# Gating the last groups' MLP units on VectorE and moving their steps closer in a transformer block on one core

**Profile.** The page is one execution under the profiler, slowest core; times in us unless marked ns, Lnnn a source line. Parts: engine busy times, 40 slices in busy tenths (PEclk is TensorE's granted clock), DMA queues, the critical chain, the costliest instruction groups (busy, mean ns, idle before and its releaser), DMA issues.

```text
span 556.8 us, 12824 instructions
## 1 busy us (share of the span) xinstructions
PE 453.0 (81%) x4994; PEld 299.7 (54%) x4994; DVE 333.2 (60%) x628; ACT 293.6 (53%) x651; POOL 232.4 (42%) x228
## 2 busy tenths in 40 slices
PE   4435698687977898998889889898889899897685
PEld 3214376564755575765566557565566565442232
DVE  2207579765765767786668776676557766433132
ACT  4042276565564656566846674766456536542432
POOL 4054163340614154455625563344514414444633
PEclk9996579988788879799999999999699999997889
DMA  3545544614444143526242524251401400000000
GB/s 101 144 149 136 155 140 136 181 40 162 125 155 150 47 133 118 162 55 192 67 134 70 181 78 156 63 166 38 144 21 39 138 3 21 2 20 1 20 19 19
DMA packets 64078, 54.03 MB, mean 97 GB/s; under 512 B 4045, under 2 KB 61843, under 8 KB 64019
## 3 DMA queue, kind: packets, MB, share of 16 engines
q1 hardware_dynamic: 63908, 53.20, 32.1%
q10 hardware_dynamic: 110, 0.02, 0.0%
HBM read 8.49 MB, written 2.11 MB: 19 GB/s over the span
## 4 chain that ended last, share of the span: by engine, by line
PE 41%; SPq 19%; DMA 10%; ACT 9%; issue 8%; POOL 7%; DVE 5%; ACTq 0%; DVEq 0%; POOLq 0%
SPq L575 15%; PE ps_o L336 7%; PE ps_g L262 6%; PE ps_g L390 5%; PE ps_b L319 5%; PE ps_a L299 5%; DMA q_st<-top_t 5%; PE ps_g L377 3%; DMA q_st<-part_q 3%; ACT probs L788 2%; POOL hid L676 2%; PE ps_g L286 2%; DVE top L946 1%; PE ps_g L348 1%; PE ps_g L351 1%
## 5 line engine op out<-in xcount | busy, mean ns | idle before, releaser
L946 DVE TENSOR_REDUCE top<-ps_a 128x4 f32<-128x512 f32 x256 | 169.2, 680 | 112.1 <-PE ps_a L299 111.4
L788 ACT ACTIVATE probs<-ps_b 128x512 f32<-128x512 f32 x256 | 150.0, 597 | 154.5 <-PE ps_b L319 153.9
L299 PE MATMUL ps_a<-k_st,q_st 73*128 73x128 bf16 x1024 | 107.9, 233 | 26.6 <-DVE top L946 8.3
L319 PE MATMUL ps_b<-q_st,k_st 75*128 75x128 bf16 x1024 | 103.9, 226 | 18.1 <-DMA q_st<-top_t 9.5
L299 PEld LDWEIGHTS ps_a<-k_st,q_st 73*128 73x128 bf16 x1024 | 72.0, 103 | 81.8 <-issue 56.2
L319 PEld LDWEIGHTS ps_b<-q_st,k_st 75*128 75x128 bf16 x1024 | 70.9, 101 | 26.5 <-DMA q_st<-top_t 10.9
L336 PE MATMUL ps_o<-probs,v_pad 128*32 128x128 f32 x2048 | 75.7, 293 | 0.0
L336 PEld LDWEIGHTS ps_o<-probs,v_pad 128*32 128x32 f32 x2048 | 56.4, 116 | 25.7 <-issue 16.1
L673 POOL TENSOR_SCALAR unit_th<-unit_th 128x512 f32<-128x512 f32 x32 | 20.2, 632 | 96.5 <-ACT unit_th L802 96.5
L262 PE MATMUL ps_g<-norm,w_t 128*128 128x512 f32 x80 | 45.2, 650 | 3.8 <-DVE hid L1022 2.1
L648 POOL TENSOR_TENSOR full_q<-full_q,swap_q 128x512 f32<-128x512 f32 x8 | 10.2, 1270 | 91.4 <-DMA swap_q<-part_q 91.4
(11 more groups left out here) (126 smaller groups left out, 648.4 us busy)
## 6 DMA issues: line engine op xcount, KB each, us to landing
q_st<-part_q SPq DMA_DIRECT2D x144, 128.0 KB
k_st<-part_k SPq DMA_DIRECT2D x144, 128.0 KB
x_in<-in_x SPq DMA_DIRECT2D x16, 256.0 KB, 4.1
s_in<-in_fside_BxSxS SPq DMA_DIRECT2D x8, 256.0 KB, 5.0
swap_q<-part_q SPq DMA_DIRECT2D x16, 128.0 KB, 2.6
upd<-part_k SPq DMA_DIRECT2D x16, 128.0 KB, 2.3
out<-t SPq DMA_DIRECT2D x8, 256.0 KB, 3.5
probs<-in_L_cond_gu_w SPq DMA_DIRECT2D x2, 256.0 KB, 3.7
```

Of the source, the lines that this page charges most:

```text
L299: mm = pe.matmul(ps_a[q % 2][:, j * S:(j + 1) * S], st[0][i][0:R_MAX, h, b * S:(b + 1) * S], st[1][i][0:R_MAX, h, b * S:(b + 1) * S], star ...
L319: mm = pe.matmul(ps_b[q % 2][:, j * S:(j + 1) * S], st[1][i][0:R_END, h, b * S:(b + 1) * S], st[0][i][0:R_END, h, b * S:(b + 1) * S], star ...
L788: act.activation(probs[:, n % 2, q * T:(q + 1) * T], ps_b[q % 2][:, :], ACT.Exp, scale=SCALE).then_inc(exp_done, 1)
L946: dve.tensor_reduce(top[:, n // 2 % 2, n % 2, QH * q:QH * (q + 1)], ps_a[q % 2][:, :].rearrange("p (h k) -> p h k", h=QH), AX.X, ALU.max). ...
```

**Timings so far.**

- median of 3 runs: 560.82 us (558.88, 560.82, 568.05)
- profiled execution, own time: 558.57 us
- its span, first to last instruction: 556.8 us
- mean granted clock of TensorE: 0.914
- busy PE / DVE / ACT / POOL: 453.0 / 333.2 / 293.6 / 232.4 us (81 / 60 / 53 / 42%)

**Computes.**

```
x = rmsnorm(tokens) * (1 + 0.1*tanh(scale)) + shift          # FiLM from the condition
tokens += merge(attention(rope(q), rope(k), v, mask)) @ out_w.T + out_b
query, src = rmsnorm(tokens), rmsnorm(seq_tokens)
update = (merge(attention(cq, ck, cv, mask)) @ mha_out_w.T + mha_out_b) * any_valid
gate = sigmoid(concat(tokens, update) @ gate_w.T + gate_b)
tokens += gate * update
g, val = split(rmsnorm(tokens) @ gu_w.T + gu_b)              # 512 hidden features each
return tokens + (silu(g) * val) @ down_w.T + down_b
```

**Modification.**

`BANKS` goes from 3 to 7: the two `ps_a` and the two `ps_b` banks join the pool, with an `until` of 242 and 258 and, at first use, a wait for the last maxima or the last exponentials. `post(g, step)` replaces the fixed distances: for groups 5 and 6, and more for group 7, the steps behind the cross attention stand closer; group 4 keeps its own. `mlp(g)` places a gate and a value unit every two steps from 28, 23, 23 and 18 behind `after(g)` for groups 4 to 7. For groups 4 to 7 the gating of a unit moves from POOL to VectorE: ScalarE writes the tanh into one of two tiles in turn (`unit_th` and a token tile that is free by then) and half of the biased unit into `hid`, and VectorE computes (tanh + 1) * hid in one instruction, then the product with the value unit as before. The tanh of unit j waits only for the multiply of unit j - 2. For groups 5 to 7 `residual2` moves to VectorE too, in two instructions in place of three.

By these rules group 7 has mo at t=262, gate product 265, tanh 266, residual 267, square 268, sums 269, mean 270, root 271, factors 272, normalized tile 273, units 274 to 281, down halves 283 and 284. Group 6 has its units at 263 to 270 and down halves at 272 and 273; group 5 units at 247 to 254 and down halves at 256 and 257; group 4 units at 236 to 243 and down halves at 245 and 246.

```diff
@@ -40,7 +40,7 @@
 POS = {one: p for p, one in enumerate(ORDER)}
 LEAD = 4
 SETS = 3
-BANKS = 3
+BANKS = 7
 
 FIRST, LAST = -3 * 16, (PHASES + 3) * 16
 
@@ -66,8 +66,17 @@
     if g < 4:
         at = ((28, 33, 41, 47), (32, 35, 43, 51), (33, 37, 45, 52), (55, 56))
     else:
-        at = ((28, 31, 33, 36), (29, 32, 35, 37), (32, 35, 37, 40), (40, 41))
+        m = {4: 28, 5: 23, 6: 23, 7: 18}[g]
+        at = ((m, m + 2, m + 4, m + 6), (m + 1, m + 3, m + 5, m + 7), (m + 2, m + 4, m + 6, m + 8), (m + 9, m + 10))
     return tuple(tuple(after(g) + k for k in one) for one in at)
+
+
+def post(g, step):
+
+    early, late, last = {"mo": (7, 7, 6), "update": (8, 8, 7), "gate": (13, 10, 9), "tanh": (14, 11, 10),
+                         "residual": (15, 12, 11), "square": (18, 13, 12), "sums": (20, 15, 13),
+                         "mean": (21, 16, 14), "root": (22, 17, 15), "turn": (24, 20, 16), "normed": (25, 21, 17)}[step]
+    return after(g) + (early if g < 5 else late if g < 7 else last)
 
 
 W_Q, W_K, W_V, W_OUT, W_FILM, W_CQ, W_CK, W_CV, W_MO, W_GATE, W_GU, W_DOWN = 0, 1, 2, 3, 4, 6, 7, 8, 9, 10, 12, 20
@@ -141,6 +150,8 @@
         upd = sb("upd", [D, T])
         gate_th = sb("gate_th", [D, T])
         unit_th = sb("unit_th", [D, T])
+
+        last_th = [unit_th, turned_in[0]]
         swap_to = [sb("swap_q", [D, T]), upd]
         hid = sb("hid", [D, 4, T])
 
@@ -165,7 +176,8 @@
         ps_a = [bank("ps_a0"), bank("ps_a1")]
         ps_b = [bank("ps_b0"), bank("ps_b1")]
         ps_o = bank("ps_o")
-        ps_g = [bank(f"ps_g{k}") for k in range(BANKS)]
+
+        ps_g = [bank(f"ps_g{k}") for k in range(BANKS - 4)] + ps_a + ps_b
 
         ident_in, tables_in, cond_in, mask_loaded, heads_in, early_in, late_in, v_bias_in = (
             sem("ident_in"), sem("tables_in"), sem("cond_in"), sem("mask_loaded"), sem("heads_in"), sem("early_in"),
@@ -234,7 +246,7 @@
 
             return 7, 8, 9, 10
 
-        mean_order = sorted([(c_prep(g), "ss2", g) for g in range(G)] + [(after(g) + 21, "ss3", g) for g in range(G)])
+        mean_order = sorted([(c_prep(g), "ss2", g) for g in range(G)] + [(post(g, "mean"), "ss3", g) for g in range(G)])
 
         def mean_rank(key):
             return [one[1:] for one in mean_order].index(key) + 1
@@ -246,11 +258,14 @@
         @block.tensor
         def _(pe):
             fills, left, until = [0] * BANKS, [0] * BANKS, [FIRST] * BANKS
+            until[3:] = [4 * (UNITS - LEAD) + 2] * 2 + [4 * UNITS + 2] * 2
 
             def take(key, t, held, readers=1):
 
                 k = until.index(min(until))
                 wait(pe, emptied[k], left[k])
+                if fills[k] == 0 and k >= 3:
+                    pe.wait_ge((max_done, exp_done)[(k - 3) // 2], NQ * UNITS)
                 fills[k] += 1
                 left[k] += readers
                 until[k] = max(until[k], t) + held
@@ -472,15 +487,15 @@
                     if t == c_prep(g) + 8:
                         taken(pe, ("r2", g))
                         dense(("cq", g), t, 2, w_t[:, W_CQ, :], norm2[:, :])
-                    if t == after(g) + 7:
+                    if t == post(g, "mo"):
                         pe.wait_ge(att_set, 2 * POS[CROSS, g] + 2)
                         dense(("mo", g), t, 2, w_t[:, W_MO, :], att_c[:, :])
-                    if t == after(g) + 13:
+                    if t == post(g, "gate"):
                         gate_product(g, t)
-                    if t == after(g) + 20:
+                    if t == post(g, "sums"):
                         pe.wait_ge(sq3_set, g + 1)
                         column_means(("ss3", g), t, gate_th[:, :])
-                    if t == after(g) + 24:
+                    if t == post(g, "turn"):
                         turn_factors(("r3", g), t, r3, root3_set, g)
                     for j in range(4):
                         if t == gates[j]:
@@ -562,7 +577,7 @@
             def swap(r, g):
                 sp.wait_ge(sin_set[r], g + 1)
                 if r == 1:
-                    wait(sp, gate_mul, sum(after(e) + 15 < s_prep(g) + 9 for e in range(G)))
+                    wait(sp, gate_mul, sum(post(e, "residual") < s_prep(g) + 9 for e in range(G)))
                 for two in range(2):
                     sp.dma_start(swap_to[r][64 * two:64 * two + 64, :], sined[r][64 - 64 * two:128 - 64 * two, :]
                                  ).then_inc(swapped[r], 16)
@@ -703,12 +718,12 @@
                         take_hi(0, cp_at)
                     if t == c_prep(g) + 14:
                         take_mid(0, cp_at)
-                    if t == after(g) + 15:
+                    if g < 5 and t == post(g, "residual"):
                         residual2(g)
-                    if t == after(g) + 22:
+                    if t == post(g, "root"):
                         root(g, 1)
                     for j in range(4):
-                        if t == mlp(g)[0][j] + 2:
+                        if g < 4 and t == mlp(g)[0][j] + 2:
                             gated_unit(g, j)
 
         @block.scalar
@@ -796,12 +811,18 @@
             def gated_unit(g, j):
 
                 to = full_in(act, ("g", g, j))
-                wait(act, g_mul, 4 * g + j)
+                if g < 4:
+                    th, scale, bias = unit_th, 1.0, late[:, L_GUB + j:L_GUB + j + 1]
+                    wait(act, g_mul, 4 * g + j)
+                else:
+                    th, scale, bias = last_th[j % 2], 0.5, half_g_b[:, j:j + 1]
+                    wait(act, g_mul, 4 * g + j - (j > 0))
+                    full_in(act, ("v", POS[SELF, 7]))
                 if g and j == 0:
                     full_in(act, ("down", g - 1))
-                act.activation(unit_th[:, :], to[:, :], ACT.Tanh, scale=0.5, bias=half_g_b[:, j:j + 1]
+                act.activation(th[:, :], to[:, :], ACT.Tanh, scale=0.5, bias=half_g_b[:, j:j + 1]
                                ).then_inc(taken_sem(("g", g, j)), 1)
-                act.activation(hid[:, j, :], to[:, :], ACT.Identity, bias=late[:, L_GUB + j:L_GUB + j + 1]
+                act.activation(hid[:, j, :], to[:, :], ACT.Identity, scale=scale, bias=bias
                                ).then_inc(taken_sem(("g", g, j)), 1)
 
             def keep_y(g):
@@ -884,9 +905,9 @@
                         keep_hi(0, cp_at)
                     if t == c_prep(g) + 13:
                         keep_mid(0, cp_at)
-                    if t == after(g) + 14:
+                    if t == post(g, "tanh"):
                         gate(g)
-                    if t == after(g) + 18:
+                    if t == post(g, "square"):
                         square3(g)
                     for j in range(4):
                         if t == mlp(g)[0][j] + 1:
@@ -1016,7 +1037,22 @@
                 dve.scalar_tensor_tensor(by_batch(upd[:, :]), by_batch(src[:, :]), late[:, L_MOB:L_MOB + 1], keep,
                                          ALU.add, ALU.mult).then_inc(taken_sem(("mo", g)), 1)
 
+            def residual2(g):
+
+                taken(dve, ("gate", g))
+                dve.scalar_tensor_tensor(gate_th[:, :], gate_th[:, :], 1.0, upd[:, :], ALU.add, ALU.mult
+                                         ).then_inc(gate_mul, 1)
+                dve.wait_ge(gate_mul, g + 1)
+                wait(dve, stored[g % 2], 16 * (g // 2))
+                dve.scalar_tensor_tensor(t2[g % 2][:, :], gate_th[:, :], 0.5, t1[g % 4][:, :], ALU.mult, ALU.add
+                                         ).then_inc(t2_set, 1)
+
             def hidden(g, j):
+                if g >= 4:
+
+                    taken(dve, ("g", g, j))
+                    dve.scalar_tensor_tensor(hid[:, j, :], last_th[j % 2][:, :], 1.0, hid[:, j, :], ALU.add, ALU.mult
+                                             ).then_inc(g_mul, 1)
                 src = full_in(dve, ("val", g, j))
                 dve.wait_ge(g_mul, 4 * g + j + 1)
                 dve.scalar_tensor_tensor(hid[:, j, :], src[:, :], late[:, L_GUB + 4 + j:L_GUB + 5 + j],
@@ -1096,11 +1132,13 @@
                         mean_of(("ss2", g), ms2)
                     if t == c_prep(g) + 4:
                         normed2(g)
-                    if t == after(g) + 8:
+                    if t == post(g, "update"):
                         update(g)
-                    if t == after(g) + 21:
+                    if g >= 5 and t == post(g, "residual"):
+                        residual2(g)
+                    if t == post(g, "mean"):
                         mean_of(("ss3", g), ms3)
-                    if t == after(g) + 25:
+                    if t == post(g, "normed"):
                         normed3(g)
                     for j in range(4):
                         if t == mlp(g)[2][j]:
```

**After the run.** The edit saved 3.1% of the run time.

The changed kernel takes 542.8 us (median of 4 runs, 540.62 to 552.41) against 559.88 (median of 4, 558.88 to 568.05): a ratio of 0.9685, 95% interval 0.9636 to 0.9733. The profiled execution took 540.62, its span 538.8. The forecast was 542, its span 538.7. Some executions run some per cent slower (552.41 is one, and so are the profiled ones of e4 and e12); medians take them in, ratios leave them out.

The account below looks back on a forecast made before the run. TensorE was taken to bound the kernel up to W, a chain of waits after it. W at 506.2 plus 32.5 gave a 538.7 span, plus 1.8 around it 540.5, in median terms 542 us against 560.8; range 535 to 550.

Parts of the forecast that it names:

- The tail: From W to the span's end: walked to 31.8 us, taken as 32.5 with handovers, against 57.1 before.
- The shift: Steps of groups 5 and 6 moved ahead of W add 6.5 us of PE work there; no gain claimed.
- W: End of the last product with the values (t=258): 499.7 us before, forecast at 506.2.
- The stalls ahead of W: PE's pauses from t=240 to W: sum set equal to before's 3.6 us, with stalls of 1.8 and 0.5 foreseen.
- the later bound: Bound on the stalls ahead of W: as much again as before's 3.6 us, so W 3.6 later.
- A: As rival: stalls ahead of W recovered, 538 us, chance 0.10. As point: first scores of the last attention (t=224).
- The unknown multiply: VectorE's gating multiply with both tiles in SBUF, 128x512: no measured row, taken at 0.74 us, worst 1.27.
- The shared port: VectorE with two SBUF inputs and POOL exclude each other; group 7's root or unit (6,3) up to 1.02 us late.
- B: Rival: closer steps push back, in-order waits replace bank waits, four at 1.8 us each: 549; chance 0.16.
- C: Rival: a pause before group 7's mo or sums drops TensorE's clock, 2.9 us a drop: 545 to 548; chance 0.13.
- D: Rival: clock falls at t=240 and stays low over 56 us of PE work, in whole 598 us; chance 0.03.

Follow-up runs that it names:

- e4: The changed kernel with the steps of the kernel before, gating and residual on VectorE and seven banks kept; 544.5 us, ratio 0.9667 to before.
- e12: The changed kernel with 44 needless POOL instructions reading SBUF through nearly all of the tail; 547.5 us, ratio 0.9732 to before.
- e1: The changed kernel with group 5's second residual in a tile of its own, not waiting for group 3's store; 540.3 us, ratio 0.9693 to before.
- e8: e1 with the two maxima banks eligible from step 240 in place of 242; 540.9 us, ratio 0.9621 to before.
- e9: The changed kernel run again unaltered, on one chip with e10 to e12; 543.5 us, ratio 0.9738 to before.
- e10: The kernel of e8 run again, on the chip of e9; 535.2 us, ratio 0.9573 to before.
- e3: The changed kernel with gating of groups 4 to 7 on POOL again, with one tanh tile; 550.7 us, ratio 0.9795 to before.
- e11: The kernel of e8 with the steps of the kernel before, on the chip of e9; 540.5 us, ratio 0.9702 to before.
- e7: The changed kernel with the second residual of groups 5 to 7 on POOL again; 541.3 us, ratio 0.9624 to before.
- e6: The kernel before with the pool of seven banks alone; 552.8 us, ratio 0.9825 to before.

**Why the prediction was right, step by step.**

**The tail** was walked to 32.5 and took 32.2, in five executions of this order (changed, e1, e8, e9, e10). Its reasons hold: units 1.72 apart, set by PE (the chain above), one pause of 1.14 before group 7's output product where 1.3 was walked, clock at 1.00. e3 shows that the gating is what the old beat hung on.

**The shift** of 6.5 us ahead of W: e11 and e10 differ in the order alone, ran at 1.00 and have no pause over 0.9 there. PE's busy time goes from 50.84 to 57.34, which is the 6.5; the stretch goes from 52.4 to 58.0, 5.6, since e10 pauses less. The sentence that the gain is not there is borne out by e4.

**The stalls ahead of W** are the step that failed. Two of the three that the trace shows were foreseen, gate unit (4,0) with 0.5 (0.46) and gate unit (4,2) with 1.8 (1.66, and 1.83 in e1). The third was not: "the residual waits for a tanh of t=235", and "SP only sees outputs ready earlier", left out that group 5's residual waits for SP's store of group 3, which is issued at t=237 behind a transfer of the maxima, a step after the residual is now due. It is written in `residual2` as the wait on `stored`; at t=239 it had been free of charge. e1 prices it at 1.7 to 2.0 us at equal clock. The stalls so came to more than the 3.6 that I had set (0.46 + 0.55 + 1.40 + 1.66 = 4.1, and some 1.6 given away at half speed from 473.8 to 477.2), inside the later bound. A to W was 8.3 longer than before, not 6.5: 6.3 of work at full clock, 0.5 more of pauses, 1.6 of low clock. That W was met (506.6 for 506.2) is partly luck: A came 1.45 us earlier than in the profile before, and the low clock behind A happened to be in both.

**The unknown multiply** was taken at 0.74 and took 0.69. **The shared port** shows in one place of the changed kernel, as the Trainium skill's rule in "SBUF — State Buffer", section "Who interferes with whom", had it: POOL's root of group 7 took 1.38 beside a gating multiply, and 1.01 with none beside it. POOL's timeline:

```profile
504.38 1.01 POOL L658 TENSOR_TENSOR f<-f 128x4 f32<-128x4 f32 x1 [28.93 <-DVE f L1016]
519.33 1.38 POOL L658 TENSOR_TENSOR f<-f 128x4 f32<-128x4 f32 x1 [13.95 <-DVE f L1016]
```

and VectorE's, at the second of these:

```profile
519.16 0.69 DVE L1054 SCALAR_TENSOR_TENSOR hid<-turned_in,hid 128x512 f32<-128x512 f32 x1
```

The root ends 0.86 behind the multiply; its 0.37 more are off the path, and less than the 1.02 that the prediction allowed. e12 shows the block under full load, and that it costs the tail 0.4 us there and not the 2.0.

**The rivals.** A, the stalls recovered, gave 538 as its time; it is what e10 does by two small edits (535.2). B came true in one piece, the store's wait, where four were priced. C and D did not occur in the tail; ahead of W the clock was low behind A and behind the stalls. D's 56 us of work does not come out of its rows: 27.9 and the 6.5 ahead of W and 26 behind it are 60, so that D in whole would have given 602; nothing else hangs on it.

**What I held of the parts afterwards** was worse than the sum. I credited the order with half of the gain and the banks with little. The single edits say, at equal clock: gating 9.0 us alone, banks 6.0 alone, both with the residual 17.3 of the 18, the order under 1 as delivered and 3.9 with its two waits removed. The order alone on the kernel before was not run.

**What to carry to other kernels.**

When a step is moved earlier in an order written by hand, go through every wait that it carries, the stores of the tile that it writes among them, and compare each with the step at which that one is now issued; a wait that never showed is no proof that it is free. Where one engine's work fills the stretch ahead, moving work there is a shift of the same size, and what gains is removing the pauses: here a tile and a bank of two steps earlier made the difference between a reordering worth under 1 us and one worth 3.9. To compare variants whose early part wanders, cut the profile at a point where the code begins to differ, and look at the granted clock behind the cut before calling a difference of 2 us the work of an edit. And when an engine is loaded to see whether it disturbs another, see what of its own work stands behind the load.

**What the runs showed of the hardware.**

The granted clock fell to 0.50, the lower of TensorE's two levels, behind some pauses of PE and not behind others as long. At A it fell behind waits of 1.31 (e7), 1.60 (changed) and 1.88 us (before) and not behind 1.51 (e6) or 1.12 (e10). Between 466 and 474 it fell among pauses of 0.55, 1.40 and 1.66 in the changed kernel, and stayed at 1.00 among 1.08, 0.59 and 1.95 in e3. In these runs the length of the pauses alone does not say whether it falls; the low stretches ahead of W lasted some 3.5 to 7 us.

POOL and VectorE hold each other up in both directions when both read SBUF and VectorE has two inputs there: the second does not finish its 512 columns until some 0.5 us behind the end of the first, whichever engine that is (e12: 0.52 to 0.56 for VectorE, 0.48 to 0.49 for POOL). What it costs depends on where they meet: beside a POOL that hardly paused, half of the multiplies of 0.69 took 0.94 to 1.09 and the others nothing more, POOL's instructions of 0.63 took up to 1.16, and in the changed kernel a 128x4 power took 1.38 in place of 1.01.
